# The row maxima of causal attention: a ring of four single banks, or of two slots of two banks

### What does this kernel compute?

```python
x = x + attention(layernorm(x)) + moe(layernorm(x))     # x: 1 x 4096 x 256, float32

def attention(x):                                       # 16 heads of 16 columns
    q, k, v = split(x @ c_attn_w + c_attn_b)
    scores = where(causal, einsum('bhqd,bhkd->bhqk', q, k) / sqrt(16), min)
    attn = softmax(scores)                              # heads 0 to 2: times a factor per key, normalised again
    return einsum('bhqk,bhkd->bhqd', attn, v) @ c_proj_w + c_proj_b

# moe: 8 experts, top 2, capacity 1280, gelu between two matmuls
```

### What does the change do?

A unit of the ring of maxima is now a pair of row blocks (i, i + 1) with the same keys c. psM has two slots of two banks instead of four of one. PE fills the two banks with two matmuls (part 0 and part 1) and waits for the slot only ahead of part 0; it signals VectorE after part 1. Where both blocks have the same width (512), one VectorE instruction reduces 2 x 512 columns to two columns of mxp; elsewhere (128 and 256, 384 and 512, on the diagonal) two instructions do. A head has 72 pairs, 56 of them of equal width. The weights by which pairs are spread over the quads change (COST 96 per pair, NORMALIZE 0). In PE's loop the halves of pairs are spread between the four score matmuls. The transposes of the maxima take one slot of the ring, as before, which is now one of two.

```diff
-TILES_LATE = [(i, c) for c in range(NCH - 1, -1, -1) for i in range(max(4 * c, HALF), NT)]
-TILES_EARLY = [(i, c) for c in range(NCH // 2 - 1, -1, -1) for i in range(4 * c, HALF)]
+TILES_LATE = [(i, c) for c in range(NCH - 1, -1, -1) for i in range(max(4 * c, HALF), NT, 2)]
+TILES_EARLY = [(i, c) for c in range(NCH // 2 - 1, -1, -1) for i in range(4 * c, HALF, 2)]
 NTL = len(TILES_LATE) + len(TILES_EARLY)
 LATE_OVER = NQ - 6
 START = 1
 CREDIT = 2
 RING = 3
-MAX_RING = 4
-
-
-def tile_width(tile):
+MAX_RING = 2
+
+
+def tile_widths(tile):
+
     i, c = tile
-    return min(CH, (i + 1) * P - c * CH)
+    return [min(CH, (row + 1) * P - c * CH) for row in (i, i + 1)]
...
-    COST, NORMALIZE, FINISH = 64, 700, 1200
+    COST, NORMALIZE, FINISH = 96, 0, 1200
...
-                spent += tile_width(stream[t]) + COST
+                spent += sum(tile_widths(stream[t])) + COST
...
-                psM = scope.enter_context(nc.psum_tensor("psM", [P, MAX_RING, CH], F32))
+                psM = scope.enter_context(nc.psum_tensor("psM", [P, MAX_RING, 2, CH], F32))
...
-                FIRST_TURN = len(TILES_LATE) + M_LINKS + 1
-                assert FIRST_TURN + 2 < len(FIRST_TILES)
+                FIRST_TURN = len(TILES_LATE) + M_LINKS
+                assert FIRST_TURN < len(FIRST_TILES)
...
                         dve.wait_ge(m_ready, START + n + 1)
-                        dve.tensor_reduce(mxp[:, i, c:c + 1], psM[:, slot, 0:tile_width(tile)], AX, ALU.max).then_inc(m_done, 1)
+                        first, second = tile_widths(tile)
+                        if first == second:
+                            ins = dve.tensor_reduce(mxp[:, i:i + 2, c], psM[:, slot], AX, ALU.max)
+                        else:
+                            dve.tensor_reduce(mxp[:, i, c:c + 1], psM[:, slot, 0, 0:first], AX, ALU.max)
+                            ins = dve.tensor_reduce(mxp[:, i + 1, c:c + 1], psM[:, slot, 1, 0:second], AX, ALU.max)
+                        ins.then_inc(m_done, 1)
...
-                    def tile(n, slot, jg, tile):
+                    def tile(n, slot, jg, tile, part):
 
                         i, c = tile
-                        w = tile_width(tile)
+                        i, w = i + part, tile_widths(tile)[part]
                         diagonal = c == i // 4
 
-                        pe.wait_ge(m_done, START + n + 1)
+                        if part == 0:
+
+                            pe.wait_ge(m_done, START + n + 1)
                         r = take_group()
                         rows = slice(r, r + PAIRS * HD)
-                        ins = pe.matmul(psM[:, slot, 0:w], qa[jg][rows, i * P:(i + 1) * P], ka[jg][rows, c * CH:c * CH + w],
+                        ins = pe.matmul(psM[:, slot, part, 0:w], qa[jg][rows, i * P:(i + 1) * P], ka[jg][rows, c * CH:c * CH + w],
                                         start=True, stop=not diagonal, tile_position=(r, 0))
                         if diagonal:
-                            ins = add_mask(psM[:, slot, w - P:w], maskS, r, slice(0, P))
-                        ins.then_inc(m_ready, 1)
+                            ins = add_mask(psM[:, slot, part, w - P:w], maskS, r, slice(0, P))
+                        if part == 1:
+                            ins.then_inc(m_ready, 1)
...
-                                for t, of_next in tiles[n * len(tiles) // 4:(n + 1) * len(tiles) // 4]:
-                                    if t == LATE_AT:
+                                for at in range(2 * n * len(tiles) // 4, 2 * (n + 1) * len(tiles) // 4):
+                                    (t, of_next), part = tiles[at // 2], at % 2
+                                    if t == LATE_AT and part == 0:
 
                                         pe.wait_ge(loaded[1 - j], START + FIRST_LOAD + LOAD * i)
                                     unit = t + turns_before(u)
-                                    tile(before_head + unit, max_slot(j, unit), 1 - j if of_next else j, STREAM[t])
+                                    tile(before_head + unit, max_slot(j, unit), 1 - j if of_next else j, STREAM[t], part)
```

More of the change, by code:

```diff
@@ L73, in spread @@
         early_end, late_end = len(TILES_EARLY) - ahead, NTL - ahead
-        total = sum(tile_width(t) + COST for t in stream) + NCH * NORMALIZE + 2 * FINISH
+        total = sum(sum(tile_widths(t)) + COST for t in stream) + NCH * NORMALIZE + 2 * FINISH
         beside, t, spent = [], 0, 0
@@ L921, in negm_at @@
                 def negm_at(slot):
-                    return psM[:, slot, :].bitcast(F16)[0:(PARTS + 1) * NT, 0:P]
+                    return psM[:, slot, 0, :].bitcast(F16)[0:(PARTS + 1) * NT, 0:P]
                 def heads(eng, step):
@@ L1277, in _ @@
                         n = t + (t > FIRST_TURN)
-                        tile(n, n % MAX_RING, 0, at_tile)
+                        for part in range(2):
+                            tile(n, n % MAX_RING, 0, at_tile, part)
                         if t == FIRST_TURN:
```

### What does the profiler show before the change?

One profiled execution on the slowest core, in us unless ns is written; L12 is line 12 of the kernel. 1 busy time (PEld: TensorE's weight loads), 2 busy tenths in 40 slices (PEclk: granted clock), 3 DMA queues, 4 the chain that ended last, 5 costly groups with the idle time before them and its releaser, 6 DMA issues. The chain is left out here.

```text
span 2473.3 us, 56285 instructions
## 1 busy us (share of the span) xinstructions
PE 2211.4 (89%) x16851; PEld 1181.7 (48%) x16852; DVE 1576.4 (64%) x2931; ACT 1377.3 (56%) x2707; POOL 486.6 (20%) x644
## 2 busy tenths in 40 slices
PE   6565999999985999999999999999999999999987
PEld 5225999999971233333334333333343333333335
DVE  6522222222215998897897987888889789789604
ACT  1231211111110377787786777777777777777872
POOL 1362322222224002102012020120220211204000
PEclk9787999999995699999998999999999999999988
DMA  8593111111102001101101011010110100001002
GB/s 314 108 123 65 34 38 36 36 36 36 38 26 64 1 14 34 30 19 29 30 19 35 14 34 28 19 29 22 27 34 15 34 27 21 29 22 33 2 1 68
DMA packets 74412, 100.47 MB, mean 41 GB/s; under 512 B 16266, under 2 KB 54936, under 8 KB 73976
## 3 DMA queue, kind: packets, MB, share of 16 engines
q1 hardware_dynamic: 59880, 71.29, 11.1%
q0 software_dynamic: 10064, 21.94, 3.2%
q10 hardware_dynamic: 4224, 4.19, 0.5%
HBM read 70.70 MB, written 26.15 MB: 39 GB/s over the span
## 5 line engine op out<-in xcount | busy, mean ns | idle before, releaser
L1079 DVE TENSOR_REDUCE mxp<-psM 128x1 f32<-128x512 f32 (+2 forms) x2304 | 1324.3, 639 | 251.8 <-PE psM L1211 131.2
L1150 ACT ACTIVATE probs<-psS 128x512 f32<-128x512 f32 (+1 forms) x2192 | 1132.2, 594 | 412.8 <-PE psS L1231 309.1
L1231 PE MATMUL psS<-qa,ka 50*128 50x512 f16 (+3 forms) x2304 | 694.9, 373 | 53.0 <-ACT probs L1150 49.7
L1211 PE MATMUL psM<-ka,qa 48*128 48x512 f16 (+2 forms) x2304 | 668.9, 379 | 64.9 <-DMA ka<-qk_scratch 35.3
L1253 PE MATMUL psO<-probs,vh 128*32 128x512 f32 (+2 forms) x5056 | 592.3, 549 | 2.3 <-ACT attn L1163 2.0
L1211 PEld LDWEIGHTS psM<-ka,qa 48*128 48x128 f16 x2304 | 173.3, 95 | 483.3 <-DVE mxp L1079 379.6
L1231 PEld LDWEIGHTS psS<-qa,ka 50*128 50x128 f16 x2304 | 178.8, 94 | 302.7 <-ACT probs L1150 277.7
L822 PEld LDWEIGHTS psH<-xgT,w_now 128*128 128x128 f32 x2272 | 266.4, 193 | 3.5
L822 PE MATMUL psH<-xgT,w_now 128*128 128x128 f32 x2272 | 266.6, 276 | 0.0
L759 DVE COPY xgT<-psX 128x256 f32<-128x256 f32 x71 | 30.2, 425 | 351.1 <-PE psX L810 351.1
L1063 POOL COPY vh<-v_all 128x544 f32 x14 | 9.4, 671 | 1087.6 <-PE psO L1253 1087.6
(11 more groups left out here) (145 smaller groups left out, 1360.8 us busy)
## 6 DMA issues: line engine op xcount, KB each, us to landing
w_sb<-w SPq DMA_DIRECT2D x16, 1024.0 KB, 10.2
y_scratch<-wv SPq DMA_DIRECT2D x71, 128.0 KB, 1.7
qa<-qk_scratch SPq DMA_DIRECT2D x116, 64.0 KB
ka<-qk_scratch SPq DMA_DIRECT2D x116, 64.0 KB
w_sb<-x SPq DMA_DIRECT2D x8, 512.0 KB, 5.1
xn_scratch<-w_sb ACTq DMA_DIRECT2D x8, 512.0 KB, 5.4
qk_scratch<-s_st SPq DMA_DIRECT2D x16, 256.0 KB, 10.5
qk_scratch<-work SPq DMA_DIRECT2D x16, 256.0 KB, 10.6
```

The source lines that it names most:

```text
L1079: dve.tensor_reduce(mxp[:, i, c:c + 1], psM[:, slot, 0:tile_width(tile)], AX, ALU.max).then_inc(m_done, 1)
L1150: act.activation(probs[u % 2][:, m, 0:w], psS[:, n % RING, 0:w], ACT.Exp).then_inc(exp_done, 1)
L1211: ins = pe.matmul(psM[:, slot, 0:w], qa[jg][rows, i * P:(i + 1) * P], ka[jg][rows, c * CH:c * CH + w], start=True, stop=not diagonal, tile ...
L1231: ins = pe.matmul(out_at[:, col:col + w], ka[j][rows, kb * P:(kb + 1) * P], qa[j][rows, (qt + 1) * CH - w:(qt + 1) * CH], start=True, stop ...
```

### How fast was the old version?

| | before |
|---|---|
| median of three runs | 2485.5 us |
| the profiled execution, its own time | 2474.99 us |
| its span | 2473.3 us |
| PE / VectorE / ScalarE busy, whole span | 2211.4 / 1576.4 / 1377.3 us |
| PE / VectorE / ScalarE busy, 1600 to 1700 us | 93.76 / 87.61 / 79.39 us |
| the same, 1700 to 1800 us | 91.44 / 82.16 / 74.03 us |
| granted clock of TensorE, these two stretches | 1.00 / 0.97 |

### What happened to the run time?

Slower: a run takes 1.6% more time than it did.

The changed kernel took 2522.26 us (median of four runs, 2515.47 to 2527.13), against 2484.8 us for the kernel before in the same comparison: ratio 1.016, 95% interval 1.0129 to 1.0192. The prediction was 2457 us; the change made the kernel slower by 37 us.

The account below looks back on a forecast made before the run. It took PE, VectorE and ScalarE as coupled by small rings, none saturated, VectorE tightest behind PE's own order. From 2485.5 us it took 25 for 15 heads (1.7 each) and 5 for head 0: 2455, given as 2457, range 2410 to 2518.

Parts of the forecast that it names:

- the wide reduction: Maxima on VectorE: one instruction for two in 56 of 72 pairs, 87 ns off each, 4.9 us a head.
- the coarser hand-over: PE-VectorE ring: waiting for both banks and releasing them together costs 0.09 us a quad, 3.2 us over 36 quads.
- VectorE is the tightest behind PE's own order: Attention stage: 973 reductions occupy VectorE 603.5 us of 800; PE's weight loads wait 177.2 us for it.
- Head 0's maxima: Maxima ahead of all scores: nothing to lose by the coarser hand-over, a gain of up to 4.9 us.
- The strongest way to slower: Each quad loses 0.2 us to hand-over, 7.2 us a head against 4.9: 2515 us; slower by over 0.2%: chance 0.36.

### Why was the prediction wrong?

**Main cause.** PE's program has 36 steps for each head: in each, the tiles of maxima that the spread gives it, four score matmuls, and the products of the quad before. The changed spread put three pairs, six tiles against four banks, into five of these steps, which had had four, six, three, four and six tiles. In such a step PE comes to the third pair before VectorE has freed a slot for it, and PE works in program order: in the step followed through the timeline PE waited 1.17 us there, and the last score, the products and ScalarE waited behind it. The five steps grew from 15.28 to 18.42 us a head; the other 31 together shrank by 0.7. Most of this comes with the spread, whatever the hand-over: with each bank reduced and handed over by itself, but the new order and spread kept, the five steps still took 17.17 us and the kernel 2509.18. Handing over whole pairs makes it worse. With exactly two pairs in every step, and nothing else changed, the same ring and the same 1024-column reduction took 2459.48 us, against 2495.86 for the kernel before beside it, where the changed kernel had taken 2522.26 against 2484.8.

The terms of a head, by the profiles: the prediction had -4.9 us for the wide reduction, +3.2 for the coarser hand-over and nothing for the spread, -1.7 together. Measured were -0.9, +1.8 and +1.6, +2.5 together (in heads wholly at TensorE's full clock -0.65, +1.5 and +1.05).

Point by point:

- *VectorE is the tightest behind PE's own order, so time taken off it shortens a head.* This is the step that failed first. A plain step, with two pairs, takes 2.50 us before and 2.48 after, and also 2.48 with the wide reduction alone undone. It is set by a loop of PE and ScalarE: products, first score, its exponential, fourth score, products. VectorE was 88 and 82% busy in the two stretches shown, near enough to look like the limit, and PE's loads did wait 177 us for it in 800 us; but a load that waits ahead of a score that has to wait for ScalarE anyway costs nothing (in a plain step of the changed kernel such a load waited 0.46 us, and the step took 2.48 all the same). The Trainium skill, "Perfetto Trace Analysis", section "Optimizing Scalar/DVE Operations", says that grouping operations helps if the engine is saturated, and that where it isn't but causes bubbles on others, breaking instructions up may let work be completed sooner. The trace agrees in part: undoing the grouping together with the whole-pair start and release took the period from 101.53 to 100.63 us. It was the release by single banks that helped, for undoing the grouping alone took the period up to 102.43 us. With two pairs in every step neither mattered: heads at the full clock took 94.55 us with single banks and 94.64 with whole pairs.
- *One instruction in place of two saves 87 ns a pair.* The mechanism holds, the term was mis-sized. Busy time over count gives 1183 against 1240 ns, 57 ns less. In the maxima of head 0, where VectorE hardly ever stops, PE's loads for a pair follow each other by 1.13 us with the wide reduction and by 1.20 us with it undone: 67 ns less. So 3.2 us of VectorE a head were freed and not 4.9, and undoing the wide reduction alone lengthened the head by only 0.9.
- *The coarser hand-over gives back 0.09 us a quad, evenly, because VectorE must wait for two banks.* Wrong in place and kind. Plain steps lost nothing. Against the kernel before, the growth sits in steps 7, 10, 32 and 34, by 0.4 to 1.5 us each (step 7 follows a step with three pairs); step 1 also grew by 0.64 on the mean, but only by 0.16 in heads at the full clock. With the order kept, starting late on a pair cost 0.07 us a head and releasing late 0.95, both together 1.8, by one profile of each kernel.
- *Nothing was said of the spread.* The diff changes both weights of the spread and its grain. The prediction took PE's work as unchanged and never counted pairs for each step; steps 1, 10 and 32 went from 4, 3 and 4 tiles to 6. With the old hand-over this, with the new order, cost 1.6 of the 2.5 us a head.
- *Head 0's maxima gain up to 4.9 us.* They gained nothing: 89.5 us before and 90.1 after from the first copy of the values to the first products. The wide reduction did give 3.7 us there (93.8 us with it undone), and the rest of the change took as much.
- *The strongest way to slower, 2515 us.* Its size was nearly met (2522), by another mechanism: it spread 0.2 us over each quad. That is luck.

The measured time lies 4 us above the top of the range. The sum of the prediction gives 2455 us; the 2457 behind it is no rounding, but the 2 us change nothing here.

### What carries over to other kernels?

Before costing a faster instruction, follow one full turn of the steady loop through the timeline and write down which engines are in it; an engine at 88% can be outside. When a change makes the unit of a ring larger, count how many units each step of the in-order producer holds against the number of slots: a step with more units than slots can stall the producer for a whole consumer instruction, with all that stands behind it. It need not: going from three pairs to two shortened steps 10 and 32 by 1.0 and 1.5 us at the full clock, but steps 1, 6 and 34 only by 0.2 to 0.4, and a step of the kernel before with six tiles against four banks took 2.48 us, like a plain one. And when the unit of work changes, the way it is spread is part of the change; test it by itself, as here it decided the sign. When two kernels differ by less than 1%, compare stretches at the same granted clock before giving a cause.

### What did the runs show of the hardware?

- VectorE's reduction from PSUM had a smaller fixed part than durations suggest. The records last 683 ns for 512 columns and 1220 for 1024, which leaves 146 ns beside the columns; but back to back such reductions follow each other every 0.60 and 1.13 us, which leaves some 0.06. The changed kernel in head 0's maxima, start and length:

```profile
790.50 0.10 PEld L1220 LDWEIGHTS psM<-ka,qa 48*128 48x128 f16 x2 [1.03 <-DVE mxp L1082]
...
791.63 0.10 PEld L1220 LDWEIGHTS psM<-ka,qa 48*128 48x128 f16 x2 [1.03 <-DVE mxp L1082]
...
793.89 0.11 PEld L1220 LDWEIGHTS psM<-ka,qa 48*128 48x128 f16 x2 [0.93 <-DVE mxp L1082]
```

  and the kernel with the wide reduction alone undone:

```profile
790.12 0.10 PEld L1216 LDWEIGHTS psM<-ka,qa 48*128 48x128 f16 x2 [1.41 <-DVE mxp L1081]
...
791.32 0.10 PEld L1216 LDWEIGHTS psM<-ka,qa 48*128 48x128 f16 x2 [1.09 <-DVE mxp L1081]
...
793.71 0.10 PEld L1216 LDWEIGHTS psM<-ka,qa 48*128 48x128 f16 x2 [1.09 <-DVE mxp L1081]
```

- A single VectorE instruction reads across two PSUM banks while PE fills two others, at nearly the same rate a column as within one bank: 1220 - 683 = 537 ns for 512 more columns, 1.05 ns each, against 1.02 ns from 384 to 512 columns within one bank (683 - 553 ns).
- TensorE ran at half its clock (granted 0.51) for 7 us in the kernel before (1725 to 1732 us) and for 14 us in the changed one (1749 to 1763 us), each time after 10 us in which it had been busy for some 7, and a head with such a stretch took 102.13 and 106.76 us, where the next one took 95.96 and 97.86.
